# Cross-attention outputs made with channels on the partitions, probabilities normalized before their transposes

**Profile.** How to read it: one execution, slowest core, us unless ns; L and a number is a source line. 1 busy time by engine, 2 the same in 40 slices (tenths; PEclk the granted TensorE clock), 3 DMA queues, 4 the chain that set the end, 5 groups by cost and what they waited for, 6 DMA issues and landing times.

```text
span 3861.0 us, 98648 instructions
## 1 busy us (share of the span) xinstructions
PE 3450.8 (89%) x37314; PEld 2313.7 (60%) x37314; DVE 2297.9 (60%) x6821; ACT 1714.4 (44%) x4677; POOL 218.5 (6%) x360
## 2 busy tenths in 40 slices
PE   8999999999999999999986777888888888888884
PEld 4665666566666666566654565666666666666663
DVE  2434343434334343434444553888999999989997
ACT  3434343433434343434432334555555555555552
POOL 0000000000000000000000000010000001100000
PEclk9999999999999999999997898999999999999996
DMA  2211000000000000000005111000000000000000
GB/s 79 52 23 25 18 11 18 11 19 10 19 11 18 17 11 18 11 19 10 19 5 129 46 37 49 19 19 22 19 24 19 19 19 20 22 19 19 24 7 8
DMA packets 118877, 92.99 MB, mean 24 GB/s; under 512 B 36176, under 2 KB 117504, under 8 KB 118272
## 3 DMA queue, kind: packets, MB, share of 16 engines
q1 hardware_dynamic: 118784, 91.65, 8.7%
HBM read 70.62 MB, written 12.60 MB: 22 GB/s over the span
## 4 chain that ended last, share of the span: by engine, by line
issue 85%; PE 5%; POOL 4%; DVE 3%; DMA 1%; ACT 1%; POOLq 0%; SPq 0%; DVEq 0%; ACTq 0%
PE banks L1201 1%; PE banks L1276 1%; PE banks L1220 1%; POOL rstd L834 1%; POOL z_barred L876 1%; POOL match_w L868 1%; DMA xb_in<-x_after_a 1%; POOL match_w L866 0%; PE banks L1154 0%; POOL rstd L857 0%; ACT selT L1739 0%; PE banks L1174 0%; POOL rstd L861 0%; PE banks L1268 0%; DMA xb_res<-x_after_a 0%
## 5 line engine op out<-in xcount | busy, mean ns | idle before, releaser
L934 PE MATMUL banks<-cT,wkv 128*128 128x512 f32 x1024 | 509.3, 621 | 5.2 <-ACT kT L1607 0.9
L934 PE MATMUL banks<-wkv,cT 128*128 128x512 f32 x1024 | 480.4, 602 | 16.4 <-ACT v L1607 15.0
L1633 ACT ACTIVATE probs<-banks,neg_max 128x256 f32<-128x256 f32 x512 | 237.4, 470 | 404.1 <-DVE neg_max L2020 404.1
L2027 DVE COPY probsT<-banks 128x512 f32<-128x512 f32 x256 | 177.0, 692 | 295.3 <-PE banks L994 295.3
L1607 ACT ACTIVATE v<-banks 128x512 f32<-128x512 f32 x256 | 152.9, 597 | 447.0 <-PE banks L934 447.0
L1809 ACT ACTIVATE probs<-probs,neg_max 128x256 f32<-128x256 f32 x512 | 253.4, 497 | 161.4 <-DVE neg_max L2333 158.7
L934 PEld LDWEIGHTS banks<-cT,wkv 128*128 128x128 f32 x1024 | 175.1, 190 | 220.8 <-issue 199.1
L934 PEld LDWEIGHTS banks<-wkv,cT 128*128 128x128 f32 x1024 | 181.8, 190 | 186.0 <-issue 156.1
L1268 PE MATMUL banks<-ident,probs 128*128 128x128 f32 x1024 | 176.8, 313 | 95.4 <-ACT probs2T L1780 81.5
L2020 DVE TENSOR_REDUCE neg_max<-banks 128x2 f32<-128x512 f32 x256 | 174.0, 690 | 107.9 <-PE banks L982 107.8
L1268 PEld LDWEIGHTS banks<-ident,probs 128*128 128x128 f32 x1024 | 130.4, 158 | 151.5 <-ACT probs2T L1780 99.9
(11 more groups left out here) (306 smaller groups left out, 6513.9 us busy)
## 6 DMA issues: line engine op xcount, KB each, us to landing
c_in<-in_ctx SPq DMA_DIRECT2D x32, 512.0 KB, 4.0
cc_in<-in_ctx SPq DMA_DIRECT2D x32, 512.0 KB, 3.9
f<-in_L_ffn_f SPq DMA_DIRECT2D x8, 1024.0 KB, 8.8
x_in<-in_x SPq DMA_DIRECT2D x32, 128.0 KB, 2.0
v<-v SPq DMA_DIRECT2D x64, 64.0 KB, 2.0
x_after_a<-x_out SPq DMA_DIRECT2D x32, 128.0 KB, 1.7
xb_in<-x_after_a SPq DMA_DIRECT2D x32, 128.0 KB, 2.1
xb_res<-x_after_a SPq DMA_DIRECT2D x32, 128.0 KB, 2.3
```

The costliest lines, as they stand in the source:

```text
L934: last = pe.matmul(bank[:, cols], lhs(h), rhs(h), start=h == 0, stop=h == DH - 1)
L1633: last = act.activation(probs[:, i % 2, hh, :], s_ps[:, i % 2, hh, :], ACT.Exp, bias=neg_max[:, n:n + 1], accum_out=row_sum[:, n:n + 1])
L2027: dve.tensor_copy(probsT[:, i % 2].rearrange("p a b c -> p (a b c)"), pT_ps)\
```

**Old kernel.**

| what | value |
|---|---|
| median of 3 runs | 3867.8 us (3860.83 to 3875.61) |
| profiled execution, its own time | 3862.88 us |
| span of its profile | 3861.0 us |
| TensorE matmul busy (PE) | 3450.8 us, 89% |
| VectorE busy (DVE) | 2297.9 us, 60% |
| ScalarE busy (ACT) | 1714.4 us, 44% |
| 1000 to 1100 us: PE, DVE, ACT busy | 98.92, 40.30, 38.74 us |
| 1000 to 1100 us: granted clock | 1.00 |

**Task.**

```python
xn = _layernorm(x, ln_gamma, ln_beta)
q = (xn @ w_q).reshape(B, SQ, NUM_HEADS, DIM_HEAD)
kv = context @ w_kv
k, v = jnp.split(kv, 2, axis=-1)
...
scores = jnp.einsum('bqhd,bkhd->bhqk', q * SCALE, k)
attn = jax.nn.softmax(scores, axis=-1)
out = jnp.einsum('bhqk,bkhd->bqhd', attn, v).reshape(B, SQ, INNER)
out = out @ w_out + b_out
return out * jnp.tanh(gate[0])
```

**Change tried.** The probabilities of a head pair are divided by their row sums on VectorE, in SBUF, ahead of their transposes. The output product takes the values as the stationary operand and the transposed probabilities as the moving one, so that its result stands with channels on the partitions; its loops go batch, key tile, head instead of head, batch, key tile. The transposes of the output rows and the division behind them are gone, and ScalarE copies the outputs from PSUM directly.

```diff
-        o_ps = banks[:, 4:6, :].rearrange("p a b -> p (a b)")
+        oT_ps = banks[:, 4:6, :].rearrange("p a (i n) -> p (a i) n", n=P)
...
@@ -984,7 +981,7 @@
                     last.then_inc(s_made.sem, 1)
 
                 def transposed_probs(i):
-                    pe.wait_ge(probs_ready.sem, probs_ready.at(r, i + 1))
+                    pe.wait_ge(probs_scaled.sem, probs_scaled.at(r, i + 1))
                     if i >= 1:
                         pe.wait_ge(pT_ready.sem, pT_ready.at(r, i))
                     else:
@@ -998,19 +995,14 @@
                     pe.wait_ge(pT_ready.sem, pT_ready.at(r, i + 1))
                     if i == IT // 2:
                         pe.wait_ge(proj1_read.sem, proj1_read.at(r, 0))
-                    for hh in range(2):
-                        cols = slice((2 * i + hh) * D0, (2 * i + hh + 1) * D0)
-                        for b in range(BPR):
-                            for kk in range(KT):
-                                last = pe.matmul(o_ps[b * SQ:(b + 1) * SQ, cols],
-                                                 probsT[:, i % 2, hh, kk, b * SQ:(b + 1) * SQ],
-                                                 v[:, b * KT + kk, cols], start=kk == 0, stop=kk == KT - 1)
+                    for b in range(BPR):
+                        toks = own_rows_of(b)
+                        for kk in range(KT):
+                            for hh in range(2):
+                                last = pe.matmul(oT_ps[hh * D0:(hh + 1) * D0, i, toks],
+                                                 v[:, b * KT + kk, (2 * i + hh) * D0:(2 * i + hh + 1) * D0],
+                                                 probsT[:, i % 2, hh, kk, toks], start=kk == 0, stop=kk == KT - 1)
                     last.then_inc(o_made.sem, 1)
-
-                def rows(half):
-
-                    pe.wait_ge(o_ready.sem, o_ready.at(r, half + 1))
-                    transposes(o, 4, 4 * half)(rows_ps[:, half]).then_inc(rows_made.sem, 1)
 
                 def heads():
 
@@ -1030,7 +1022,6 @@
                             transposed_probs(i + 1)
                             outputs(i)
                     if attend:
-                        rows(0)
                         outputs(IT - 1)
 
                 def projection():
@@ -1111,7 +1102,7 @@
                 heads()
                 if not attend:
                     pe.wait_ge(a_front_loaded, 64)
-                steps = ((ahead, lambda: values(0, left, 0)), (attend, lambda: rows(1)), (attend, projection),
+                steps = ((ahead, lambda: values(0, left, 0)), (attend, projection),
                          (ahead, lambda: values(1, right)), (ahead, lambda: values(2, left)), (attend, own_x),
                          (ahead, lambda: values(3, right)), (attend, own_queries_keys), (ahead, lambda: values(4, left)),
                          (attend, own_values), (not attend, skipped), (attend, own_scores),
@@ -1635,8 +1626,8 @@
                     last.then_inc(probs_ready.sem, 1)
 
                 def rows(half):
-                    act.wait_ge(rows_made.sem, rows_made.at(r, half + 1))
-                    act.activation(oT[:, 4 * half:4 * half + 4, :], rows_ps[:, half].rearrange("p (h n) -> p h n", h=4), ACT.Copy)\
+                    act.wait_ge(o_made.sem, o_made.at(r, 4 * half + 4))
+                    act.activation(oT[:, 4 * half:4 * half + 4, :], oT_ps[:, 4 * half:4 * half + 4, :], ACT.Copy)\
                        .then_inc(rows_moved.sem, 1)
 
 
@@ -2027,28 +2018,28 @@
                     dve.tensor_copy(probsT[:, i % 2].rearrange("p a b c -> p (a b c)"), pT_ps)\
                        .then_inc(pT_ready.sem, 1)
 
-                def normal_rows(half):
-
-                    eight = slice(8 * half, 8 * half + 8)
-                    dve.wait_ge(probs_ready.sem, probs_ready.at(r, 4 * half + 4))
-                    then(dve.reciprocal(row_inv[:, eight], row_sum[:, eight]), "own")
-                    dve.wait_ge(o_made.sem, o_made.at(r, 4 * half + 4))
-                    dve.tensor_tensor(o[:, 512 * half:512 * half + 512].rearrange("p (h c) -> p h c", c=D0),
-                                      o_ps[:, 512 * half:512 * half + 512].rearrange("p (h c) -> p h c", c=D0),
-                                      bc(row_inv[:, eight], 2, D0), ALU.mult).then_inc(o_ready.sem, 1)
+                def normal_probs(i):
+
+                    two = slice(2 * i, 2 * i + 2)
+                    dve.wait_ge(probs_ready.sem, probs_ready.at(r, i + 1))
+                    then(dve.reciprocal(row_inv[:, two], row_sum[:, two]), "own")
+                    for hh in range(2):
+                        last = dve.tensor_scalar(probs[:, i % 2, hh, :], probs[:, i % 2, hh, :], row_inv[:, 2 * i + hh:2 * i + hh + 1],
+                                                 None, ALU.mult)
+                    last.then_inc(probs_scaled.sem, 1)
 
                 def heads():
                     head_max(0)
                     head_max(1)
+                    normal_probs(0)
                     for i in range(IT):
                         move_probsT(i)
+                        if i + 1 < IT:
+                            normal_probs(i + 1)
                         if i + 2 < IT:
                             head_max(i + 2)
                         if ahead and i in (0, 2, 4):
                             normal_x(i // 2)
-                        if i == IT - 3:
-                            normal_rows(0)
-                    normal_rows(1)
 
                 def cross_result():
                     dve.wait_ge(proj_made.sem, proj_made.at(r, 1))
```

More of the change, by code:

```diff
@@ L231, in perceiver_kernel @@
         probsT = A("probsT", [2, 2, KT, P])
-        o = A("o_rows", [INNER])
         oT = A("oT", [IT, P])
@@ L491, in perceiver_kernel @@
         fill_moved = act_event(sem("a_fill_moved"), 22, early=2)
-        rows_made = pe_event(sem("a_rows_made"), 2)
         rows_moved = act_event(sem("a_rows_moved"), 2)
@@ L523, in perceiver_kernel @@
         o_made = pe_event(sem("a_o_made"), IT)
-        o_ready = dve_event(sem("a_o_ready"), 2)
+        probs_scaled = dve_event(sem("a_probs_scaled"), IT)
         s1_read = dve_event(sem("a_s1_read"), 1)
@@ L530, in perceiver_kernel @@
         dve_step = dve_event(sem("a_dve_step"), 7)
-        dve1_step = dve_event(sem("a_dve1_step"), 11)
+        dve1_step = dve_event(sem("a_dve1_step"), 9 + IT)
         phase_a_done = sem("phase_a_done")
@@ L536, in perceiver_kernel @@
         pT_ps = banks[:, 7, :]
-        o_ps = banks[:, 4:6, :].rearrange("p a b -> p (a b)")
+        oT_ps = banks[:, 4:6, :].rearrange("p a (i n) -> p (a i) n", n=P)
         left, right = banks[:, 6, :], banks[:, 7, :]
         s1_ps = banks[:, 0:4, 0:T * SQ].rearrange("p j (t k) -> p j t k", t=T)
-        rows_ps = banks[:, 0:2, :]
         proj_ps = banks[:, 2, 0:D]
```

**Outcome.** The edit hardly moved the run time (-0.19%).

The change gained next to nothing: the median went from 3864.22 us to 3858.35 us (15 runs each); the ratio is 0.9981, with a 95% interval of 0.9973 to 0.9990, or 7 us less (4 to 10). The forecast was 41 us less.

What follows compares the result with a forecast made beforehand. The prediction took TensorE to bound the first stage, busy 98 to 99% in a middle stretch. Its terms, -40 - 37 + 25 + 6 + 5 = -41 us, gave 3828 us, with a range of 3788 to 3864 us.

Steps and rivals of the forecast that it cites:

- eight row transposes a round gone: First stage, TensorE: removing eight transposes of finished rows per round, at 158 ns each, saves 40 us in all.
- output passes in the new order: First stage, TensorE: changing array half with every product cuts 46 ns a pass to 37 ns, saving 37 us (0 to 70).
- wait at a round's start: Before each round's first transposes: a reciprocal and two scalings on VectorE add about 0.8 us net, 25 us in all.
- last outputs wait for VectorE's copy: Each round's last outputs: without row transposes covering the copy of their probabilities, an estimated 0.2 us a round, 6 us.
- last round, with no key products: Last round of the first stage: no key products to hide VectorE's work behind, adding about 5 us.
- The way to a slower kernel: First stage: weight-load-bound output passes gain nothing, VectorE stalls every second pair's transposes; about 3895 us; slower by over 0.5%: 0.08.

**Why the prediction was wrong.**

The forecast was 3828 us, 41 us less by its five terms than the 3868 us known then. TensorE was rightly named as what bounds the first stage, and each term was rightly placed on its path. The main cause of the near-zero result is that two gains on TensorE, 44 us together, were paid back with 36 us of new waits, 24 us of them at the start of every round, where the scaling of the first head pair has no other work beside it. With the scaling of that one pair left out, the kernel came out 0.76% (29 us) faster than the changed one, and its first stage, from its first store to its last, 24.2 us shorter. That much had been priced in. What made the forecast wrong is above all one gain, in the second line, of which a third came:

| term | forecast us | measured us | from |
|---|---|---|---|
| eight row transposes a round gone | -40 | -32 | (0.58 + 0.43) x 32 |
| output passes in the new order | -37 | -12 | 0.047 x 8 x 32 |
| wait at a round's start | +25 | +24 | (0.98 - 0.22) x 31 |
| last outputs wait for VectorE's copy | +6 | +7 | (10.17 - 9.32 - 0.62) x 32 |
| last round, with no key products | +5 | +5 | its head pairs 18.3 us instead of 13.3 us |
| sum | -41 | -8 | first stage from first to last store: -8.2; medians: -6 |

The measured terms are differences of starts in one round's timeline. The row transposes of a round took 0.58 and 0.43 us; 16 output passes got 0.047 us shorter; from the first scores to the first transposes pass 0.98 us more, of which 0.22 us come back at the next keys; the last output passes start 0.85 us behind the ones before them, of which 0.62 us are the passes' own.

- **The step that failed.** It was argued that the score passes, which change quarter with every product, cost 0.31 ns a column, and the output passes, four in a row on one half of the array, 0.72 ns, so that changing halves with every product would let neighbours overlap and bring a pass from 46 ns to 37 ns. By the same measure, busy time over count, it went to 43 ns; that the average from start to start is now 38 ns, close to the forecast, is chance, as that was 41 ns before. What the step had wrong: it took it that nothing overlapped yet. Taken one by one, the 16 passes of a head pair started two by two already before the change: seven couples and two single passes, a couple every 58 ns, 512 ns from the first start to the last. After it they were eight couples, again every 58 ns, and 463 ns. The order does act, but only on that one step: with four passes in a row put back in the changed kernel, the 512 ns came back, the 16 passes took 0.67 us instead of 0.62 us, and the kernel was 0.34% (13 us) slower.
- **Why the score passes were cheaper by the column.** They go through four quarters and start four by four, 6 to 7 ns apart, a four every 216 ns, for 256 columns. For one part of the array that is 216 / 256 = 0.84 ns a column; for the output passes it is 58 / 64 = 0.91 ns, nearly the same. So the factor between 0.31 and 0.72 ns came in the main from four parts at a time against two, and the new order left the two as they were.
- **What sets the 58 ns** is neither the streamed columns (a couple still followed every 58 ns with 32 in place of 64), nor the height of the array used (the same with 64 rows in place of 128), nor the bank written (the same with the two heads in two banks). The self-attention's output passes of the same round stream only 16 columns, with the same 64 weight columns but through four quarters: they start four by four, and a four follows every 59 ns, about 16 ns a pass ((1045.49 - 1044.44) / 64). On the whole array, with 128 weight columns, passes start one by one, behind the second 112 ns apart with 16 streamed columns, and 109 ns apart in the row transposes. With 16 streamed columns, then, the step is 59 ns for 64 weight columns and 112 ns for 128: it goes with the weight columns, as it would if each part had to load its weights before its next pass. That the passes that start together stand on different parts is not recorded; it is read from their number, one on the whole array, two on two halves or two quarters, four on four. The output products on four quarters were not tried. The two groups with 16 streamed columns in the timeline of the kernel before:

```profile
1034.19 0.52 PE L934 MATMUL banks<-wv_void,xn1T 128*128 128x16 f32 x4
...
1044.44 1.12 PE L1089 MATMUL banks<-v,p1T 64*64 64x16 f32 x64
1045.49 2.05 PE L934 MATMUL banks<-xnT,wq 128*128 128x128 f32 x16
```

- A page bears on this. The Trainium skill, "TensorE: Matmul & The Clock Gate", in its section on LDWEIGHTS, gives the load as the number of columns over 1.2, in ns, whatever the rows. By it an estimate is 53 ns for 64 columns and 107 ns for 128. The steps of 58 ns and of 109 to 112 ns are close to these, and the 58 ns with 64 rows as with 128 agree. The same page, in "The mechanism", lets a load run beside a matmul only when their row groups differ. The scores that started before the end of the half-height outputs agree; the full-height output passes don't, which ran two at a time on the same 128 rows, 58 ns for two, as the half-height ones did on different rows. Here the measurement decides.
- **The row transposes** were over-priced by a quarter, the second miss. Their busy time over their count, 158 ns, contains the tail of each row of four. In a row they start 109 ns apart; start to start, four cost 0.58 us before the outputs and 0.43 us before the projection. Making them twice added 0.87 us a round.
- **The start of a round** was right in place and size: reciprocal and scalings end about 0.8 us after the exponentials, the wait rose from 0.28 to 1.27 us, and 0.22 us came back because the next keys no longer wait for ScalarE. The forecast named neither that nor the 0.14 us by which the exponentials end later.
- **The last outputs and the last round** came out as forecast, partly by luck: the 5 us of the last round had no working. In the last round the transposes of the first and the last pair start at these times, before and then after the change:

```profile
1985.43 0.66 PE L994 MATMUL banks<-ident,probs 128*128 128x128 f32 x4 [1.73 <-ACT probs L1633]
...
1998.73 0.63 PE L994 MATMUL banks<-ident,probs 128*128 128x128 f32 x4 [1.08 <-DVE probsT L2027]
```

```profile
1972.60 0.66 PE L991 MATMUL banks<-ident,probs 128*128 128x128 f32 x4 [2.58 <-DVE probs L2027]
...
1990.90 0.66 PE L991 MATMUL banks<-ident,probs 128*128 128x128 f32 x4 [1.23 <-DVE probs L2027]
```

The first wait grew by another 0.85 us, which the table leaves out.

- **The way to a slower kernel** that was named had two halves: that the passes are bound by loading their weights and gain nothing, and that VectorE stalls every second pair. The passes did gain little, and their steps do go with the weight columns; VectorE did not stall the pairs inside the loop, where a pair takes 3.56 us without idle time.

**What to carry to other kernels.**

Before you forecast that a new order lets instructions overlap, look at their single starts: they may overlap already, and a lower cost per column elsewhere may come from more parts of the array at a time. Take what an instruction costs from start to start, since busy time over count holds the tail of each row. Work moved to an idle engine is free inside a loop that has other work for the busy one, and costs its full length at each restart of that loop; price each restart by itself, times the number of rounds. Here the one pair at the start cost over three times what the whole change gained.

**What the runs showed that was not expected.**

- One part of the array took a pass with 64 weight columns every 58 ns, whether it streamed 16, 32 or 64 columns, on 64 rows or 128, and with the results in one bank or two. Two parts in turns gave two passes in that time, four gave four.
- Passes can be recorded as starting out of the order of the program. With four passes in a row on one half in the program, most of them still started two by two. With the outputs on 64 rows, two score passes started (1045.48 us) before the last two output passes (1045.53 us), and the border between the two groups became 0.16 us shorter a pair; five such borders a round make 5 x 0.16 x 32 = 26 us, about the 25 us that this run gained.
